# Expert stage: the addition of a block's rows is issued ahead of two weight slabs

### Which function is being tuned?

```python
g = jax.nn.silu(h @ w1.T) * (h @ w3.T)              # w1, w3: 2048 x 1024 for each expert
out = out + jnp.einsum('tf,hf->th', g, w2[e]) * wfull[:, e:e + 1]
...
return x + out.reshape(B, S, HID)
```

### What was edited?

In each block's round of Pool, the addition of the block before is issued before the second slab of the first products and the fourth slab of the second products, and not behind them. The instructions, their waits and their number stay the same.

```diff
                         rows(m + 2)
                     again13(m, 0)
                     again2(m - 1, 2)
+                    if m > 0:
+                        add_rows(m - 1)
                     again13(m, 1)
                     again2(m - 1, 3)
-                    if m > 0:
-                        add_rows(m - 1)
                     again13(m, 2)
                     again2(m, 0)
```

### What does the profiler show before the change?

One profiled execution on the slowest core, in us unless ns is written; L12 is line 12 of the kernel. 1 busy time (PEld: TensorE's weight loads), 2 busy tenths in 40 slices (PEclk: granted clock), 3 DMA queues, 4 the chain that ended last, 5 costly groups with the idle time before them and its releaser, 6 DMA issues. The chain is left out here.

```text
span 3180.0 us, 42394 instructions; the slowest of 8 cores (3090.3 to 3180.0 us)
## 1 busy us (share of the span) xinstructions
PE 2645.3 (83%) x13472; PEld 1119.1 (35%) x13472; DVE 1170.8 (37%) x1908; ACT 1423.0 (45%) x2024; POOL 776.5 (24%) x762
## 2 busy tenths in 40 slices
PE   4999996988898733797997999997257868999998
PEld 2433322432222321343443444443123334434433
DVE  2444444835554431111221222121889774112012
ACT  2688885568888420111121222121687745221221
POOL 1000001133331033543553555441025510000000
PEclk9999998789999966999998999999589988999999
DMA  7498878769879896949249222662833858101011
GB/s 154 87 113 100 106 94 158 262 92 106 100 94 106 249 147 135 257 114 281 38 125 247 34 38 58 168 186 42 303 49 51 139 153 219 47 27 54 14 40 47
DMA packets 109091, 384.12 MB, mean 121 GB/s; under 512 B 47166, under 2 KB 47806, under 8 KB 95936
## 3 DMA queue, kind: packets, MB, share of 16 engines
q0 software_dynamic: 75008, 264.91, 47.0%
q1 hardware_dynamic: 33872, 116.50, 12.2%
HBM read 946.02 MB, written 151.18 MB: 345 GB/s over the span
## 5 line engine op out<-in xcount | busy, mean ns | idle before, releaser
L1579 DVE TENSOR_TENSOR M_gb<-M_sil,M_ps 128x512 bf16<-128x512 f32 x156 | 107.3, 688 | 661.3 <-PE M_ptg L1521 638.7
L1552 ACT ACTIVATE M_gT<-M_ptg 128x512 bf16<-128x512 bf16 x156 | 93.2, 597 | 535.6 <-PE M_pso L1535 478.9
L1510 PE MATMUL M_ps<-B_wsx,M_xT 128*128 128x512 bf16 x1280 | 297.0, 386 | 13.6 <-DMA B_wsx<-z_w,R_widx 8.4
L391 ACT ACTIVATE B_E<-B_S 128x1024 bf16<-128x1024 f32 (+1 forms) x320 | 273.2, 897 | 53.4 <-PE B_S L345 50.6
L391 ACT ACTIVATE A_E<-A_S 128x1024 bf16<-128x1024 f32 (+1 forms) x320 | 274.9, 897 | 45.9 <-PE A_S L345 42.3
L1510 PE MATMUL M_ps<-B_wsy,M_xT 128*128 128x512 bf16 x1216 | 278.1, 382 | 12.1 <-DMA B_wsy<-b_w,R_widx 10.2
L1795 PE MATMUL D_pso<-D_wo,D_inter 128*128 128x512 bf16 x1024 | 221.7, 379 | 0.0
L1546 ACT ACTIVATE M_sil<-M_ps 128x512 f32<-128x512 f32 x156 | 93.2, 597 | 229.6 <-PE M_ps L1510 203.8
L1510 PEld LDWEIGHTS M_ps<-B_wsx,M_xT 128*128 128x128 bf16 x1280 | 125.6, 99 | 175.8 <-issue 34.9
L1510 PEld LDWEIGHTS M_ps<-B_wsy,M_xT 128*128 128x128 bf16 x1216 | 118.5, 99 | 163.8 <-issue 27.8
L378 PE MATMUL B_O<-B_E,B_vaug 128*128 128x512 bf16 (+3 forms) x640 | 169.7, 355 | 6.8 <-DVE B_E L426 5.7
(11 more groups left out here) (307 smaller groups left out, 4301.7 us busy)
## 6 DMA issues: line engine op xcount, KB each, us to landing
z_w<-b_w POOLq DMA_DIRECT2D x24, 2048.0 KB, 21.0
z_w<-b_w POOLq DMA_DIRECT2D x24, 1024.0 KB, 14.1
xm<-J_x SPq DMA_DIRECT2D x48, 512.0 KB, 8.6
J_x<-xm SPq DMA_DIRECT2D x32, 512.0 KB, 10.0
H_x<-xin SPq DMA_DIRECT2D x16, 512.0 KB, 3.7
J_x<-xin SPq DMA_DIRECT2D x16, 512.0 KB, 6.2
z_r<-J_ru SPq DMA_DIRECT2D x16, 512.0 KB, 7.8
W_r<-z_r SPq DMA_DIRECT2D x16, 512.0 KB, 10.4
```

The source lines that it names most:

```text
L391: s.activation(out=E[n % RING][:].rearrange("p (h c) -> p h c", h=2)[:, :, c0:CH], in_=S[n % 2][:].rearrange("p (h c) -> p h c", h=2)[:, : ...
L1510: mm = t.matmul(ps[s % 2][:], xT[:, dt * 128:(dt + 1) * 128], ws[p][:, o:o + CH], start=(dt == 0), stop=(dt == NDT - 1))
L1552: s.activation(out=gT[:], in_=ptg[:, 0:CH], func=AF.Identity).then_inc(gt_out.h, 1)
L1579: v.tensor_tensor(out=gb[:], in0=sil[:], in1=ps3[s % 2][:], op=ALU.mult).then_inc(g_done.h, 1)
```

### How fast was the old version?

| what | value |
|---|---|
| time, median of 3 runs | 3449.0 us (3188.43 to 3507.11) |
| the profiled execution, its own time | 3181.5 us |
| its span, slowest core (core 3) | 3180.0 us, granted clock 0.921 |
| spans of the 8 cores | 3090.3 to 3180.0 us |
| PE / DVE / ACT / POOL busy | 83% / 37% / 45% / 24% |
| PE idle before the first products of set `wsx`, 1270 to 2230 us | 10.8 us, all on the set's DMA |
| PE idle before the first products of set `wsy`, 1270 to 2230 us | 12.1 us, most on the set's DMA |

### Faster or slower?

Change in run time: +0.95%.

| | before | after |
|---|---|---|
| median of 21 runs each | 3208.37 us (3183.84 to 3507.11) | 3241.68 us (3204.02 to 3472.18) |
| ratio | | 1.0095, 95% interval [1.0062, 1.0128] |
| profiled execution, span of core 3, the slowest | 3180.0 us | 3204.8 us |
| granted clock, core 3 | 0.921 | 0.929 |
| PE busy, core 3 | 2645.3 us | 2627.7 us |

The kernel became about 0.95% slower, some 30 us (0.0095 x 3208.37), where 12 us of gain were forecast. PE is busy for less time and has more clock, so the loss is waiting, and not slower matmuls.

What follows compares the result with a forecast made beforehand. TensorE was taken to bound the expert stage, stalling on late additions. 25 us gained less 13 us given back made 12 us, from 3449 to 3437 us (about 3170 us at the profiled level), range 3150 to 3500 us.

Steps and rivals of the forecast that it cites:

- TensorE's stalls on late additions: Expert stage: five DVE waits for additions, TensorE standing 43.5 us; each shortened 3.5 to 7 us, some 25 us together.
- 13 us given back to late weights: Expert stage: slabs issued behind Pool's wait for DVE land later, so TensorE waits for first-product weights; costs 13 us.
- no effect on ordinary rounds: Expert-stage rounds without stalls: the addition goes out only about 0.5 us earlier, and nobody waits for it.
- The way that the prediction named for the other side: Stalled rounds: slabs up to 19.5 us later, queue idles, TensorE loses about 35 us net, 3484 us; no separate chance given.

Runs made afterwards that it cites:

- half of the change: Kernel before, with the addition issued ahead of the fourth second-product slab only, still behind the second first-product slab; 3204.01 us in a single run, before 3174.53 to 3205.42.

### Why was the prediction wrong?

It named TensorE's stalls on late additions as what the change acts on, and put their gain at 25 us, 13 us given back to late weights, 12 us net, with no effect on ordinary rounds. The kernel became 0.95% slower, ratio to before 1.0095 [1.0062, 1.0128], some 30 us. The forecast median of 3437 us started from three runs with a median of 3449.0 us; over 21 runs the kernel before had 3208.37 us, so only the difference can be judged.

The step that failed is the one on ordinary rounds: "In ordinary rounds the addition goes out only about 0.5 us earlier, and nobody waits for it." The first half is off by little: on core 3 it goes out 0.8 us after DVE's eviction ends in both kernels (1852.64 to 1853.44 us before, 1856.87 to 1857.67 us after), so it is not earlier at all. The second half looked at the addition and not at what was moved behind it. Before, Pool's two slab issues filled its wait for DVE. After, Pool stands idle through that wait (33 additions wait for it 217 us in all on core 3, 7 and 73.5 us before), and then issues the addition and everything that has fallen behind in one unbroken row, at intervals of 1.3 us, up to and into TensorE's transposes at the end of the block: 8 that turn the next block's rows and 4 of the gated result. On cores 0 to 3 the signal that the last of those transposes are done then reaches DVE late, by a median of 1.85 and 1.93 us on cores 1 and 3 and of 0.19 and 0.32 us on cores 0 and 2. DVE's product, its copy of the turned rows and TensorE's next block hang on it one behind the other with no slack, so the round grows from 22.25 to as much as 24.2 us. That is the main cause: on core 3, the slowest, quiet rounds (those of 21 to 24.4 us) lost 43.0 us, and TensorE idled 58.0 us (37.6 + 20.4) ahead of first products for the turned rows, a wait that the profile before does not have.

The runs that show it: the change with Pool held until the transposes were done brought quiet rounds back to 22.25 us on every core and the ratio to before to 1.0015 [0.9968, 1.0061]; the change with the 8 transposes moved one step earlier gave 0.998 [0.9945, 1.0014], with quiet rounds of 22.25 to 22.40 us on cores 0 to 2 and 22.77 us on core 3; and the change with additions that moved nothing kept rounds of 24.2 us on core 3, so it is not the addition's traffic. With half of the change, where no issue overlapped the last four transposes, the 24.2 us came all the same; with the old order and just two issues moved into the transposes it mostly did not (22.41 to 22.45 us). An unbroken row of issues is what the slow cases share. By what means it makes the signals late is not shown.

The waits of TensorE in the expert stage of core 3 add up to the outcome: 58.0 us more for the turned rows, 33.4 us less for late additions, 18.0 us more for DVE's products (19.7 against 1.7 us, both stalls while DVE waited for an index load), 4.8 us less for slabs, together 37.8 us more, and the stage took 36.0 us longer.

The rest, point by point. That TensorE's stall on the additions would shrink was right, and by more than forecast: from 43.5 to 10.1 us on core 3. That part would come back was right in kind and wrong in place. The forecast sought it in the weights of the first products; more of it went to the index load of a later block, for which DVE waited 44.8 us instead of 15.5, and TensorE for DVE's products 19.7 us instead of 1.7. One pair of rounds shows the exchange: in the burst (a stretch in which weights are loaded) at 1700 us the evictions of `pso` stood at 1667.74, 1709.00 and 1739.32 us before and at 1667.49, 1698.07 and 1736.80 us after, so 10.7 us won in the first round were given back but for 2.3 us in the second. Net, rounds other than the quiet ones took 7.1 us less on core 3 and between -0.1 and 18.5 us less on the other cores. With the quiet rounds repaired, core 3's stage was 10 us shorter than before (915.4 against 925.8 us, one execution each): the forecast 12 us were about the size of that part, but the sum behind it was not right in its terms, since 33.4 us were won where 25 were forecast and 18.0 us given back by another wait than the one named. On the whole kernel no gain shows (1.0015 [0.9968, 1.0061]).

The way that the prediction named for the other side, slabs that go out late and starve TensorE for 35 us, came near in size and was not what happened: in the expert stage of core 3, TensorE waited for DMAs of first-product slabs 16.9 us (9.0 + 4.2 + 3.7) after and 21.7 us (5.5 + 4.8 + 10.2 + 1.2) before, and on cores 4 to 7, with the same program, the stage became no longer (by 0.1 us at most).

How the records are to be read here: TensorE's row shows transposes of 0.39 us and the next matmuls starting on time, and only DVE's late start tells that something is amiss. The Trainium skill, page "Perfetto Trace Analysis", section "Tensor Engine Instruction (MATMUL, LD_WEIGHTS)", says that a matmul's start is recorded when it begins to fetch data, that its end is estimated, and that the semaphore update comes later, once PSUM has acknowledged the writes. The trace agrees that the update comes behind the recorded end (1864.95 and 1866.89 us); ordinarily the distance is 0.01 us here.

Open: by what path Pool's issues delay the signal, why only on cores 0 to 3, and whether recording takes part. Where the signals behind the transposes come bunched, 0.09 us apart for 1.7 us of work, as with half of the change, TensorE went on working and only its signals were late. In the round of the changed kernel that was looked at they do not (1866.89 and 1868.46 us), and there the trace does not tell late signals from late work. The four cores that suffer are also those whose semaphore updates are recorded least fully, 16,750 to 17,140 of them on cores 0 to 3 against 19,927 to 19,991 on cores 4 to 7 after, and 17,801 to 18,620 against 20,063 to 20,098 before. A run without recording was not tried.

### What carries over to other kernels?

When a wait is moved ahead of other issues on an in-order engine, ask not only what now starts earlier, but what is left waiting behind it and at which moment the engine works that off. Look for the handover with no slack in every round (here transposes, product, copy, next block), since over 1.5 us there, in 24 of the 38 rounds of core 3, outweigh a stall of 17 us that occurs once. And compare cores: with the same program, cores 0, 4, 5 and 7 had a shorter expert stage after this change, and the slowest core a longer one.

### What did the runs show of the hardware?

- With the change, a row of the addition and four or more further indirect DMA issues by Pool, 1.3 us apart, went with completions of TensorE's transposes that came late by a median of 1.9 us on cores 1 and 3, 0.3 us on core 2 and 0.2 us on core 0, and 0.01 us after the recorded end on cores 4 to 7. All cores run the same program. The experiments ran on two chips, and on both it was cores 0 to 3.
- Only TensorE's signals were late: in the expert stage of core 3 of the changed kernel 32 of the 140 updates of the four-transpose groups that the trace has came over 0.1 us behind the recorded end, and none of the 209 of DVE and 271 of ScalarE.
- Outside the bursts most of the issues in that row move nothing: slabs whose indices are all out of bounds still cost Pool 0.99 us each.
- Taking away the addition's transfer did not help, and made core 0's stage 157 us longer (1018.5 against 861.4 us).
